# Row sums of a softmax inverted as twelve columns: two 32x32 block transposes by VectorE around a short reciprocal

## The edit

The six pieces of the reciprocal (64 columns each, one per step) become four pieces in four steps: VectorE turns the 384 columns of sums over in 32x32 squares straight out of PSUM, takes the reciprocals of one column of each square (12 in all), turns these back with a broadcast of each into 32 columns, and multiplies the output. ScalarE's copy of the sums out of the bank goes, and the bank is freed by the first turn. The multiplication moves from the sixth step to the fourth. The last block of a batch runs the four pieces one after the other.

```diff
--- before.py
+++ after.py
@@ -39,7 +39,7 @@
     XPARTS = 3
     XW = T // XPARTS
     XITEMS = CT * XPARTS
-    PIECES = 6
+    PIECES = 4
     FIN_AFTER = 2
 
 
@@ -180,7 +180,8 @@
         probs = sb("probs", [128, RING * 2 * N])
         denom = sb("denom", [128, 2, 2 * N])
         o_raw = sb("o_raw", [128, N])
-        sums = sb("sums", [128, N])
+        turned = sb("turned", [128, N])
+        recip_cols = sb("recip_cols", [128, N // 32])
         recip = sb("recip", [128, N])
         o_norm = sb("o_norm", [128, N])
         wq = sb("wq", [128, CT, 128])
@@ -276,6 +277,7 @@
         pv_done = sem("pv_done")
         added = sem("added")
         o_saved = sem("o_saved")
+        cols_ready = sem("cols_ready")
         recip_ready = sem("recip_ready")
         o_normed = sem("o_normed")
         att_out = sem("att_out")
@@ -718,11 +720,6 @@
                 a(dst[:, 3 * vg:3 * vg + 3, :], bank(u)[:, 0:3 * 128].rearrange("p (t c) -> p t c", c=128),
                   ACT.Copy).then_inc(bank_free[u[0]], 1)
 
-            def save_sums(b, blk, u):
-                wait_full(act, u)
-                act.wait_ge(o_normed, PRIMED + BLOCKS * b + blk)
-                a(sums[:, :], bank(u)[:, 0:N], ACT.Copy).then_inc(bank_free[u[0]], 1)
-
             def sqrt(u):
                 wait_free(act, u)
                 a(root, gvar, ACT.Sqrt).then_inc(root_ready, 1)
@@ -781,8 +778,6 @@
                     high_part(k_hi[p % 2], i, pair_bias(bias_k, p), u)
                 elif kind == "v":
                     v_group(vals[p % 2], i, u)
-                elif kind == "finish":
-                    save_sums(b, p * CH + i, u)
                 elif kind == "groupvar":
                     sqrt(u)
 
@@ -807,7 +802,6 @@
                             normalize(NORM_STEPS[s], b + 1)
                 att_high(b, 0)
                 save_o(b, BLOCKS - 1)
-                save_sums(b, BLOCKS - 1, use(b, last, TAIL))
 
             def projection(b):
 
@@ -941,19 +935,29 @@
                 dve.wait_ge(shift_ready, k + 1)
                 v.tensor_tensor(next_b, gb, tmp, ALU.subtract).then_inc(coefs_ready, 1)
 
-            def take_recip(b, blk, u, pieces, of):
-
-                for i in pieces:
-                    cs = slice(i * N // of, (i + 1) * N // of)
-                    if i == 0:
-                        wait_free(dve, u)
-                        dve.wait_ge(o_normed, PRIMED + BLOCKS * b + blk)
-                    last = v.reciprocal(recip[:, cs], sums[:, cs])
-                if i == of - 1:
-                    last.then_inc(recip_ready, 1)
-                    dve.wait_ge(recip_ready, BLOCKS * b + blk + 1)
-                    dve.wait_ge(o_saved, PRIMED + BLOCKS * b + blk + 1)
-                    dve.wait_ge(att_out, PRIMED + 16 * (BLOCKS * b + blk))
+            def take_recip(b, blk, u, piece):
+
+
+                n = BLOCKS * b + blk
+                if piece == 0:
+                    wait_full(dve, u)
+                    dve.wait_ge(cols_ready, PRIMED + n)
+                    v.transpose(turned[:, :], bank(u)[:, 0:N]).then_inc(bank_free[u[0]], 1)
+                elif piece == 1:
+                    wait_free(dve, u)
+                    dve.wait_ge(recip_ready, PRIMED + n)
+                    v.reciprocal(recip_cols[:, :], turned[:, :].rearrange("p (c r) -> p c r", r=32)[:, :, 0])\
+                        .then_inc(cols_ready, 1)
+                elif piece == 2:
+                    dve.wait_ge(cols_ready, PRIMED + n + 1)
+                    dve.wait_ge(o_normed, PRIMED + n)
+                    v.transpose(recip[:, :].rearrange("p (c r) -> p c r", r=32),
+                                recip_cols[:, :].rearrange("p (c o) -> p c o", o=1)
+                                .broadcast_to([128, N // 32, 32])).then_inc(recip_ready, 1)
+                else:
+                    dve.wait_ge(recip_ready, PRIMED + n + 1)
+                    dve.wait_ge(o_saved, PRIMED + n + 1)
+                    dve.wait_ge(att_out, PRIMED + 16 * n)
                     v.tensor_tensor(o_norm[:, :], o_raw[:, :], recip[:, :], ALU.mult).then_inc(o_normed, 1)
 
             def att_low(b, tc):
@@ -993,7 +997,7 @@
                     for s in range(GS * i, GS * i + GS):
                         unit_of_step(s, b, last)
                         for blk, piece in PIECES_AT.get(s, ()):
-                            take_recip(b, blk, use(b, last, ("finish", blk // CH, blk % CH)), (piece,), PIECES)
+                            take_recip(b, blk, use(b, last, ("finish", blk // CH, blk % CH)), piece)
                         if s in STATS_STEPS and not last:
                             take_stats(STATS_STEPS[s], b + 1)
                     for key in completed(before[i]):
@@ -1001,7 +1005,8 @@
                     if i == (PAIRS - 1) * SLOTS + COEF_SLOT and not last:
                         coefs(b + 1)
                 att_low(b, 0)
-                take_recip(b, BLOCKS - 1, use(b, last, TAIL), (0,), 1)
+                for piece in range(PIECES):
+                    take_recip(b, BLOCKS - 1, use(b, last, TAIL), piece)
 
             def projection(b):
                 att_low(b, 1)
@@ -1017,7 +1022,7 @@
                     v.scalar_tensor_tensor(tile, tile, res_a[:, ot:ot + 1], proj_sb[:, n % 8, :],
                                            ALU.mult, ALU.add).then_inc(out_ready, 1)
 
-            for s in (o_normed, out_ready):
+            for s in (o_normed, out_ready, cols_ready, recip_ready):
                 dve.sem_inc(s, PRIMED)
             v.memset(ones[:, :], 1.0).then_inc(consts_made, 1)
             v.memset(neg_max[:, :].bitcast(fp32), 0.0).then_inc(consts_made, 1)
```

## The program it belongs to

```python
xg = x.reshape(b, 32, c // 32, T)
xn = (xg - mean(xg)) * rsqrt(var(xg) + 1e-5) * gn_w + gn_b       # group norm
q, k, v = split(qkv_w @ xn + qkv_b)                             # per head: 64 x T
weight = softmax((q * s).T @ (k * s))                           # s = 64 ** -0.25
a = v @ weight.T
out = xn + proj_w @ a + proj_b
```

## Where the time went without the edit

| what | value |
|---|---|
| time, median of 3 runs | 4150.08 us (4149.77 to 4151.28) |
| profiled execution, its own time | 4146.57 us |
| its span | 4144.8 us |
| TensorE matmuls busy | 3943.0 us (95%) |
| GpSimd busy | 2994.2 us (72%) |
| VectorE busy | 2378.5 us (57%) |
| ScalarE busy | 2352.5 us (57%) |
| granted TensorE clock, mean | 0.988 |

### Profiler output for the unedited kernel

How to read it: one execution, slowest core, us unless ns; L and a number is a source line. 1 busy time by engine, 2 the same in 40 slices (tenths; PEclk the granted TensorE clock), 3 DMA queues, 4 the chain that set the end, 5 groups by cost and what they waited for, 6 DMA issues and landing times.

```text
span 4144.8 us, 84924 instructions
## 1 busy us (share of the span) xinstructions
PE 3943.0 (95%) x31730; PEld 2474.6 (60%) x31730; DVE 2378.5 (57%) x3077; ACT 2352.5 (57%) x3255; POOL 2994.2 (72%) x1639
## 2 busy tenths in 40 slices
PE   6999999989899999998989999999998999999997
PEld 4565565656656556565665655656567565656656
DVE  4556556575455565656545656556654556555553
ACT  2555555565455555556545555555654555555563
POOL 0878777776387777777737777777773888888793
PEclk9999999999999999999999999999999999999999
DMA  2000000130400000012040000001204000000004
GB/s 73 15 19 24 15 21 24 38 89 18 146 19 15 24 20 19 21 42 86 18 146 19 18 21 21 18 21 48 79 20 147 18 21 21 15 23 19 15 22 141
DMA packets 133752, 165.88 MB, mean 40 GB/s; under 512 B 61648, under 2 KB 110800, under 8 KB 132816
## 3 DMA queue, kind: packets, MB, share of 16 engines
q1 hardware_dynamic: 133328, 160.26, 12.6%
HBM read 122.17 MB, written 38.04 MB: 39 GB/s over the span
## 4 chain that ended last, share of the span: by engine, by line
PE 83%; DVE 6%; issue 5%; DMA 2%; POOL 2%; ACT 1%; SPq 0%; DVEq 0%; POOLq 0%; ACTq 0%
PE oacc L575 24%; PE scores L555 19%; PE aux_banks L515 13%; PE pool_bank L493 12%; PE pool_bank L505 6%; PE scores L551 3%; DVE maxima L870 3%; PE scores L654 2%; POOL denom L1082 2%; PE pool_bank L532 1%; DMA att_in<-att 1%; DMA out<-probs 1%; DVE recip L951 1%; PE scores L493 1%; DVE probs L1017 0%
## 5 line engine op out<-in xcount | busy, mean ns | idle before, releaser
L1082 POOL TENSOR_TENSOR denom<-denom,probs 128x768 f32<-128x768 f32 x1536 | 2818.9, 1835 | 651.0 <-ACT probs L759 561.2
L870 DVE TENSOR_REDUCE maxima<-aux_banks 128x2 f32<-128x768 f32 x1728 | 1655.7, 958 | 1321.9 <-PE aux_banks L515 1298.1
L759 ACT ACTIVATE probs<-scores 128x768 f32<-128x768 f32 x1728 | 1346.2, 810 | 1221.5 <-PE scores L555 1219.4
L575 PE MATMUL oacc<-probs,vals 128*64 128x384 f32 x6912 | 1281.0, 492 | 0.0
L515 PE MATMUL aux_banks<-k_hi,q_hi 64*128 64x384 f32 x3456 | 763.6, 438 | 111.9 <-DVE maxima L870 108.1
L515 PEld LDWEIGHTS aux_banks<-k_hi,q_hi 64*128 64x128 f32 x3456 | 323.8, 184 | 772.6 <-issue 455.8
L575 PEld LDWEIGHTS oacc<-probs,vals 128*64 128x64 f32 x6912 | 470.1, 137 | 507.4 <-issue 479.6
L772 ACT ACTIVATE scores<-seeds 128x768 f32<-128x768 f32 x864 | 701.0, 811 | 4.3 <-DMA out<-probs 4.3
L555 PE MATMUL scores<-q_hi,k_hi 64*128 64x384 f32 x3456 | 588.8, 336 | 24.3 <-ACT scores L772 24.2
L555 PE MATMUL scores<-q_lo,k_hi 64*128 64x384 f32 x3456 | 589.9, 336 | 0.0
L555 PE MATMUL scores<-q_hi,k_lo 64*128 64x384 f32 x3456 | 586.9, 334 | 0.0
(11 more groups left out here) (90 smaller groups left out, 1686.5 us busy)
## 6 DMA issues: line engine op xcount, KB each, us to landing
seeds<-neg_rows SPq DMA_DIRECT2D x96, 384.0 KB, 3.5
xtile<-x SPq DMA_DIRECT2D x72, 384.0 KB, 3.2
att<-o_norm SPq DMA_DIRECT2D x96, 192.0 KB, 3.6
att_in<-att SPq DMA_DIRECT2D x24, 768.0 KB, 6.2
probs<-x SPq DMA_DIRECT2D x24, 768.0 KB, 4.6
out<-probs SPq DMA_DIRECT2D x24, 768.0 KB, 5.2
neg_rows<-neg_cols SPq DMA_DIRECT2D x384, 0.8 KB
xn<-x SPq DMA_DIRECT2D x4, 1152.0 KB, 8.7
```

What stands on the lines that cost most here:

```text
L575: ins = mm(oacc[head(e), 0:N], vals[p % 2][:, kt, head(e)], prob(s)[:, e * N:(e + 1) * N], start=(kt == 0), stop=(kt == KT - 1))
L759: a(prob(s).rearrange("p (h n) -> p h n", n=N), scores[:, s % 2, :, 0:N], ACT.Exp, scale=SCALE).then_inc(probs_ready, 1)
L870: v.tensor_reduce(maxima[:, :, qt, kc], aux_banks[:, :, 0:N], AX.X, ALU.max).then_inc(aux_done, 1)
L1082: gp.tensor_tensor(acc, acc, prob(s), ALU.add).then_inc(added, 1)
```

## On the chip

The kernel now needs 1.8% less time.

The kernel after takes 4076.8 us (median of 4 runs, 4075.52 to 4080.02) against 4150.15 us of the kernel before on the same chip: ratio 0.9824, 95% interval 0.9807 to 0.9841, so 73 us or 1.8% less. Its profiled execution took 4077.72 us, with a span of 4076.0 us, 68.8 us shorter than before. The mean granted clock is 0.988 in both.

The account below looks back on a forecast made before the run. The prediction took TensorE to bound the kernel, with VectorE reaching its path through the row maxima. Its terms summed as 4150 - 72 - 10 + 14 = 4082 us, between 4052 and 4125 us.

Parts of the forecast that it names:

- TensorE is bound, and VectorE reaches its path through the row maxima: Whole kernel: TensorE bounds it; VectorE reaches its path only where unit matmuls waited 108.1 us for row maxima, 86 waits.
- 72 blocks at 1.0 us each: First three pairs: removing the reciprocal piece and moving the multiplication takes back 1.0 us in each of 72 blocks, 72 us.
- The multiplication moves away from the negation, and in its new step even 1.94 us of it cost TensorE 0.3 us at most: Multiplication, two steps forward, stands alone with about 1.6 us free; even 1.94 us should cost TensorE 0.3 us at most.
- In the last pair a third of the remainder, 10 us: Last pair, with fewer projections to fill the slots: a third of the remaining wait is won, 10 us.
- The first turn delays the projections, 14 us: Bank, now freed by VectorE's first turn: 0.2 us charged in 72 blocks, 14 us added.
- Slower, if a turn is priced at 212 ns a square: Bank turn: twelve squares take 2.5 us; TensorE waits 2 us in 96 blocks, 192 us, ending 4260 us; slower 0.05.

## Afterwards

### Why the forecast time held, and which of its steps did not

**The cause.** The kernel is 73 us faster because one VectorE instruction per block, the multiplication of the output with the reciprocals, no longer waits out most of a GpSimd addition. Both read two operands from SBUF, and the traces show them one after the other. In the kernel before the multiplication was asked for 0.29 us after an addition of 1.82 us had begun and took 1.94 us, where it takes 0.56 us with nothing in its way; the row maxima behind it came late, and TensorE stood. With one GpSimd addition per block cut from 768 to 8 columns exactly there (the rest of it left out of the sums), and VectorE's program untouched, the multiplication took 0.56 us, TensorE's wait for the maxima fell from 108.1 to 47.9 us and the time to 4060.4 us. The same cut in another place of the block left 107.8 us of wait and 4138.9 us. And in the kernel after with the multiplication put back into its old step (4075.0 us), a reciprocal of 64 columns ahead of it brought 108.4 us of wait and 4157.0 us.

The Trainium skill, "SBUF — State Buffer", section "Who interferes with whom", states this rule: a VectorE instruction with two SBUF inputs contends with a GpSimd instruction that reads SBUF, the first to issue has the shared port for its whole length, and the other is blocked. The traces agree in both directions: 1.94 us for the multiplication where GpSimd was first, and 2.03 us for an addition that takes 1.82 us elsewhere, where the multiplication was ahead.

**"TensorE is bound, and VectorE reaches its path through the row maxima."** Right. TensorE's wait for the maxima fell by 68.9 us (108.1 to 39.2), the span by 68.8 us, and the smaller terms (5.3 us for the bank, 5.2 us for GpSimd, 9.2 us less of busy time) nearly cancel. Which of VectorE's instructions held the maxima up, and why, is another step.

**"72 blocks at 1.0 us each."** Mis-sized. The forecast spread the 108.1 us in 86 waits evenly over all blocks. By stretches, 13 of these waits (13.5 us) come before the step loop and didn't change, and the first three pairs of the fourth batch had none. The term was 56.2 us in 51 waits of three batches, not 72 us. All of it went.

**"The multiplication moves away from the negation, and in its new step even 1.94 us of it cost TensorE 0.3 us at most."** This is the step that failed: it took the old step to be overfull with VectorE's own work. The 1.94 us were taken as the instruction's own length, and they were mostly a wait: 0.56 us is its length alone. In its new step it took 1.35 us and cost TensorE nothing in the first three pairs. Nor was the move necessary: with the multiplication put back into the old step of the kernel after, where no reciprocal piece stands ahead of it, it took 0.72 us and the kernel 4075.0 us. Moved alone by two steps, with the old reciprocals, it gave 4072.1 us. Either half of the change is enough. Either takes the multiplication out of the phase just behind the start of an addition: it is asked for 0.30 us before the end of one in the first case, and about 0.9 us into one in the second, as in the kernel after.

The kernel before held a sign of it in its own fourth batch, whose program stands outside the loop over the first three. Its timeline there, VectorE and, from a narrower window, GpSimd:

```profile
3244.92 0.51 DVE L951 RECIPROCAL recip<-sums 128x64 f32<-128x64 f32 x1
3245.46 0.56 DVE L957 TENSOR_TENSOR o_norm<-o_raw,recip 128x384 f32<-128x384 f32 x1
...
3245.53 2.19 POOL L1082 TENSOR_TENSOR denom<-denom,probs 128x768 f32<-128x768 f32 x1
```

VectorE's instructions in these steps are the same (the statistics for a next batch, which the fourth lacks, come only in the last pair). But only 0.03 us lie between the reciprocal and the multiplication instead of 0.22, and the whole way from the last row maxima to the multiplication takes 1.89 us (3243.57 to 3245.46) instead of 2.18 (518.10 to 520.28): 0.19 us less here and 0.10 less within the negation. So the multiplication starts 0.07 us ahead of GpSimd's next addition, takes 0.56 us, and TensorE had no wait for the maxima in three pairs instead of 17 with 18.7 us. In a step that is simply overfull, 0.29 us less of VectorE would have left most of each wait of 0.7 to 1.3 us.

**"In the last pair a third of the remainder, 10 us."** The waits in the last pairs of all four batches went from 38.4 to 25.7 us (35.5 + 2.9 to 23.4 + 2.3), 12.7 us less. The size held; no run tried what is left there.

**"The first turn delays the projections, 14 us."** The mechanism was right and mis-sized: a turn takes 574 ns, and the projections waited 5.3 us in all, which are gone with ScalarE's copy kept (4068.0 us).

**"Slower, if a turn is priced at 212 ns a square."** It isn't: a turn of 384 columns, twelve squares, took 574 ns, and one of 32 columns took 212 ns. That is (574 - 212) / (384 - 32) = 1.03 ns a column, with a fixed part beside it. The Trainium skill, "Vector Engine (DVE) Microarchitecture Reference", section "The reshape front-end and per-opcode configuration", says that the transpose is pipelined to one element per cycle per lane; the trace agrees that it costs no more per column than a plain pass does (614 ns for 384 columns out of PSUM).

**The sum.** 82 us forecast as won and 14 as lost make 68 us, and the profiled executions differ by 69 us (4146.57 to 4077.72). That is partly luck. Won were 68.9 us of waits for the maxima: 56.2 where 72 were forecast, and 12.7 where 10 were. The bank took 5.3 us where 14 were forecast. GpSimd's 5.2 us more, TensorE's 9.2 us less of busy time and 1 us less of other waits were in no term. So one term too large by 16 us stood against another too large by 9 and against 8 us from the rest. The medians differ by 73 us, and the time so lies 5 us below the 4082 forecast.

### What to carry to other kernels

When a VectorE instruction with two SBUF operands shows very different times for one shape (557 ns at least, 1945 in the median), compare its start with GpSimd's. Here the difference was a wait, and shifting the instruction against the additions was enough: by taking 0.7 us away in front of it (4075.0 us) or by another place in the loop (4072.1 us). Before a total of waits is divided by the number of blocks, ask for it by stretches: here an eighth of it lay outside the loop, and the fourth of four batches had 2.9 us of the rest. Work saved on an engine that isn't the bottleneck (160.6 us of VectorE here) says nothing of the time until its place on the path is found.

### What the runs showed of the hardware beyond the expected

- VectorE's multiplication and GpSimd's additions exclude each other for a whole instruction: the multiplication takes 0.56 us alone and 1.94 us when asked 0.29 us after an addition has begun, and the addition that stands behind it takes 2.03 to 2.19 us instead of 1.82.
- Between a reciprocal and the multiplication that waits for its semaphore, 0.22 us lie in the batches inside the loop and 0.03 us in the batch outside it, and the negation is 0.10 us shorter there. There the multiplication of the kernel before starts ahead of the addition instead of 0.29 us behind its start, and a batch's first three pairs have no wait instead of 17. Why the gaps differ is not shown.
- A reciprocal costs by columns: 220 ns for 12, 2552 ns for 384, so (2552 - 220) / 372 = 6.3 ns a column, six times a turned column.
